# Routed last FFN: each slot's result scattered to its token's row, and plain loads in place of the gathers

**Trace summary.** One profiled execution on the slowest core, in us unless ns is written; L12 is line 12 of the kernel. 1 busy time (PEld: TensorE's weight loads), 2 busy tenths in 40 slices (PEclk: granted clock), 3 DMA queues, 4 the chain that ended last, 5 costly groups with the idle time before them and its releaser, 6 DMA issues.

```text
span 741.5 us, 11215 instructions; the slowest of 8 cores (730.9 to 741.5 us)
## 1 busy us (share of the span) xinstructions
PE 611.5 (82%) x3718; PEld 441.8 (60%) x3718; DVE 433.9 (59%) x903; ACT 379.0 (51%) x704; POOL 284.0 (38%) x255
## 2 busy tenths in 40 slices
PE   5799979999799986767999999777767298998970
PEld 3566537878466543354676667455444287897860
DVE  5877745251578832266757475889899434333432
ACT  4587776452477753554555455658333033443430
POOL 4155741100100003436764566226886705225014
PEclk9999999999589979999999899979896589999995
DMA  2221400000000008000000000390000201111001
GB/s 66 72 78 30 126 17 2 0 1 1 1 2 3 2 13 238 0 1 1 0 1 0 1 0 1 113 284 11 1 5 4 79 8 40 58 41 40 16 28 51
DMA packets 36664, 26.60 MB, mean 36 GB/s; under 512 B 4801, under 2 KB 34802, under 8 KB 36610
## 3 DMA queue, kind: packets, MB, share of 16 engines
q1 hardware_dynamic: 35586, 23.79, 11.3%
q0 software_dynamic: 1024, 2.10, 0.9%
HBM read 20.25 MB, written 5.51 MB: 35 GB/s over the span
## 4 chain that ended last, share of the span: by engine, by line
PE 61%; DVE 14%; POOL 8%; issue 6%; ACT 6%; DMA 2%; another core or an unknown queue 1%; SPq 1%; POOLq 0%; DVEq 0%; ACTq 0%
PE banks L1505 10%; PE banks L1538 6%; PE banks L1993 5%; PE banks L1785 5%; PE banks L1362 5%; PE banks L1415 4%; PE banks L1374 3%; PE banks L1398 3%; PE banks L1969 2%; DVE neg_max L2152 2%; POOL early_r L707 2%; PE banks L2015 2%; POOL mid L835 2%; DVE max L2553 2%; POOL sorted L716 1%
## 5 line engine op out<-in xcount | busy, mean ns | idle before, releaser
L2152 DVE TENSOR_REDUCE neg_max<-banks 128x4 f32<-128x1024 f32 x64 | 78.3, 1224 | 30.5 <-PE banks L1374 21.2
L821 POOL TENSOR_TENSOR early<-early 128x512 f32<-128x512 f32 (+1 forms) x48 | 70.9, 1501 | 45.3 <-DVE early L2409 32.7
L1505 PE MATMUL banks<-xTr,early_r 128*128 128x512 f32 (+1 forms) x304 | 81.7, 413 | 3.7 <-ACT early L1146 2.2
L1505 PEld LDWEIGHTS banks<-xTr,early_r 128*128 128x128 f32 (+1 forms) x304 | 55.0, 186 | 24.0 <-issue 4.7
L919 ACT ACTIVATE early<-banks 128x1024 f32<-128x1024 f32 x64 | 64.9, 1014 | 6.6 <-PE banks L1398 6.1
L2416 DVE TENSOR_TENSOR early_r<-early,wg_upper 128x512 fp32r<-128x512 f32 (+2 forms) x52 | 45.3, 876 | 38.0 <-ACT wg_upper L1155 37.9
L1362 PE MATMUL banks<-xT,aug 128*128 128x256 f32 x192 | 56.0, 421 | 2.2 <-ACT xT L883 1.3
L1374 PE MATMUL banks<-k_p,q_p 64*128 64x256 f32 (+1 forms) x256 | 35.1, 354 | 14.1 <-DVE neg_max L2152 10.5
L688 POOL TENSOR_TENSOR rstd<-mv,epsc 128x2 f32<-128x2 f32 x8 | 1.7, 214 | 115.0 <-DVE mv L2181 115.0
L1374 PEld LDWEIGHTS banks<-k_p,q_p 64*128 64x128 f32 (+1 forms) x256 | 21.3, 203 | 35.8 <-issue 17.4
L2635 DVE TENSOR_TENSOR mid<-banks,mid 128x256 f32<-128x256 f32 x30 | 12.7, 425 | 50.1 <-ACT mid L1276 44.0
(11 more groups left out here) (302 smaller groups left out, 1598.9 us busy)
## 6 DMA issues: line engine op xcount, KB each, us to landing
early<-in_L_ffn_h_wT SPq DMA_DIRECT2D x8, 256.0 KB, 2.9
early<-in_L_ffn_W SPq DMA_DIRECT2D x2, 1024.0 KB, 7.3
early<-in_L_ffn_Wg SPq DMA_DIRECT2D x2, 1024.0 KB, 12.5
early<-in_L_ffn_Wl SPq DMA_DIRECT2D x2, 1024.0 KB, 13.6
sorted<-max SPq DMA_DIRECT2D x2, 960.0 KB, 8.0
aug<-sorted SPq DMA_DIRECT2D x6, 320.0 KB, 3.5
result<-mid SPq DMA_DIRECT2D x30, 64.0 KB, 1.5
mid<-in_L_ffn_Wg SPq DMA_DIRECT2D x1, 1408.0 KB, 7.1
```

The lines of the kernel that those rows point to most:

```text
L821: pool.tensor_tensor(h, h, share2[0:n, j % 2, :], op=ALU.mult).then_inc(s["scaled"], 1)
L1505: ins = pe.matmul(to, w[a], x[:, b, :], start=(k == 0), stop=(k == 2))
L2152: dve.tensor_reduce(neg_max[:, g % 2, :, 2 * pair:2 * pair + 2].rearrange("p q b -> p b q"), banks[:, 2:4, :].rearrange("p b (q n) -> p b ...
```

**Old kernel.**

- time, median of 3 runs: 744.98 us (744.6 to 746.35)
- profiled execution, span of its slowest core (core 1): 741.5 us
- spans of the 8 cores: 730.9 to 741.5 us
- busy, core 1: PE (matmuls): 611.5 us (82%)
- busy: DVE / ACT / POOL: 433.9 / 379.0 / 284.0 us
- mean granted TensorE clock, core 1: 0.915
- first slot's matmul starts, last slot's result evacuated: about 592 us, 719.93 us

**Computes.**

```python
def _L3_ffn_ref(x, Wgate, bgate, W1, b1, W2, b2, Wg, bg, Wl, bl, W3, b3):
    E, H, F, K = (8, 128, 256, 2)
    gout = x @ Wgate + bgate
    topv, topi = jax.lax.top_k(gout, K)
    topw = jax.nn.softmax(topv, axis=-1)
    combine = jnp.sum(jax.nn.one_hot(topi, E, dtype=x.dtype) * topw[..., None], axis=-2)
    x1 = jnp.einsum('bsh,ehf->bsef', x, W1) + b1
    x2 = jnp.einsum('bsh,ehf->bsef', x, W2) + b2
    z = x1 * x2
    g = jnp.einsum('bsef,efg->bseg', z, Wg) + bg
    o = g * jax.nn.sigmoid(g) * (jnp.einsum('bsef,efg->bseg', z, Wl) + bl)
    y = jnp.einsum('bsef,efh->bseh', o, W3) + b3
    return jnp.einsum('bse,bseh->bsh', combine, y)
...
x = _layernorm(x + _L3_attn_ref(x, ...), axis=-1)
x = _layernorm(x + _L3_ffn_ref(x, ...), axis=-1)
```

**Change tried.**

- The results of the slots no longer go to `result3` in slot order. Each slot's 128 rows are scattered by one indirect DMA of GpSimd (`put_y`), each row to the row of its token and choice; rows of a slot that hold no token carry an id past the bound and are left out. That is 30 indirect DMAs in place of 30 plain stores and 16 indirect gathers.
- After the last slot of a half four plain loads of SyncE (`take_y`) fetch the results, already in the order of the tokens.
- So that each slot knows where its rows belong, a sorted row is one number longer (ROW3 = 129 in place of 128): its last number is the id of the row. ScalarE copies each half's rows into a buffer `xw` (`keep_rows`, 128 partitions x 1,024 numbers), and the sort sends them from there. Some small buffers of earlier layers now share one region with `xw`.
- The sort of the second half comes at slots 4 to 7 in GpSimd's order, not at slots 8 to 11, and the selection rows (`select`) are made 6 slots ahead.
- The first half's layer norm is split: its sums at m = NS + 9 = 24 and its rows at m = NS + 12 = 27 of VectorE's slots.

```diff
@@ -132,8 +134,11 @@
-    aw = [sb(f"aw{n}", [P, 3, P]) for n in range(4)]
-    wo = [sb(f"wo{n}", [P, P]) for n in range(3)]
+    spare = sb("spare", [P, 11 * P])
+    aw = [sb("aw0", [P, 3, P]), sb("aw1", [P, 3, P]), spare[:, 0:3 * P].rearrange("p (a n) -> p a n", a=3), sb("aw3", [P, 3, P])]
+    wo = [spare[:, (3 + n) * P:(4 + n) * P] for n in range(3)]
+    xw = spare[:, 0:2 * TPI * ROW3].rearrange("p (k t c) -> p k t c", k=2, t=TPI)
+    ids = sb("ids", [P, 2 * TPI + 1])
     wg_upper0 = sb_r("wg_upper0", [P, E3, I3])
@@ -153,12 +158,10 @@
-    u1 = sb("u1", [P, 4, RANK])
-    v1 = sb("v1", [P, P])
+    u1, u2 = (spare[:, n * P:(n + 1) * P].rearrange("p (c r) -> p c r", c=4) for n in (6, 8))
+    v1, v2 = (spare[:, n * P:(n + 1) * P] for n in (7, 9))
     b1 = sb("b1", [P, 4])
-    u2 = sb("u2", [P, 4, RANK])
-    v2 = sb("v2", [P, P])
-    b2 = sb("b2", [1, P])
+    b2 = spare[0:1, 10 * P:11 * P]
@@ -332,7 +335,7 @@
     stage3 = aug_flat[:, 0:BIASES]
-    slots3 = aug_flat[:, 0:NS * P].rearrange("p (s c) -> p s c", s=NS)
+    slots3 = aug_flat[:, 0:NS * ROW3].rearrange("p (s c) -> p s c", s=NS)
     bias_rows = [xTr[:, :, :].rearrange("p a n -> p (a n)"), k3[1][:, 0, 0:P]]
@@ -347,8 +350,9 @@
     whose_all = [small[:, 304 + i * NS:304 + (i + 1) * NS] for i in range(STEPS)]
-    sorted3 = [nc.dram_tensor(f"sorted{i}", (NS * P, P), F32, kind="Internal").ap() for i in range(STEPS)]
-    result3 = [nc.dram_tensor(f"result{i}", (NS * P, P), F32, kind="Internal").ap() for i in range(STEPS)]
+    sorted3 = [nc.dram_tensor(f"sorted{i}", (NS * P, ROW3), F32, kind="Internal").ap() for i in range(STEPS)]
+
+    result3 = [nc.dram_tensor(f"result{i}", (2 * TOK, P), F32, kind="Internal").ap() for i in range(STEPS)]
@@ -574,10 +579,10 @@
             if g == 11:
-                sp.wait_ge(zeros_ready, 1)
+                sp.wait_ge(zeros_ready, 2)
                 for i in range(STEPS):
                     sp.dma_start(sorted3[i].rearrange("(s p) c -> p s c", p=P),
-                                 max3[:, 0:P].rearrange("p (a c) -> p a c", a=1).broadcast_to([P, NS, P])).then_inc(slots_zeroed, 16)
+                                 max3[:, 0:ROW3].rearrange("p (a c) -> p a c", a=1).broadcast_to([P, NS, ROW3])).then_inc(slots_zeroed, 16)
             if g == 12:
@@ -616,30 +621,34 @@
-        def take_slots(i, first, last):
-
-            if i == 0:
-                sp.wait_ge(*of("b_lower", 2))
+        def take_slots(i, g):
+
             sp.wait_ge(s["sorted"], 16 * 2 * TPI * (i + 1))
-            for g in range(first, last):
-                if i:
-                    sp.wait_ge(*of("xt_full3", (i - 1) * NS + PER * (g + 1)))
-                sp.dma_start(slots3[:, PER * g:PER * (g + 1), :],
-                             sorted3[i].rearrange("(s p) c -> p s c", p=P)[:, PER * g:PER * (g + 1), :]).then_inc(s[f"landed{g}"], 16)
-
-        def keep_y(n):
-
-            i, k = divmod(n, NS)
-            sp.wait_ge(*of("y_evac", n + 1))
-            sp.dma_start(result3[i][k * P:(k + 1) * P, :], y3[:, n % 4, :]).then_inc(s[f"y_stored{n % 4}"], 16)
-
-        take_slots(0, 0, NS // PER)
-        for n in range(SLOTS):
-            keep_y(n)
-            if n == 9:
-                take_slots(1, 0, 2)
-            if n == 12:
-                take_slots(1, 2, NS // PER)
+            if i:
+                sp.wait_ge(*of("xt_full3", (i - 1) * NS + PER * (g + 1)))
+                for q in range(4):
+                    sp.wait_ge(s[f"y_stored{q}"], 16 * kept((i - 1) * NS + PER * (g + 1), q))
+            sp.dma_start(slots3[:, PER * g:PER * (g + 1), :],
+                         sorted3[i].rearrange("(s p) c -> p s c", p=P)[:, PER * g:PER * (g + 1), :]).then_inc(s[f"landed{g}"], 16)
+
+        def take_y(i):
+
+            for q in range(4):
+                sp.wait_ge(s[f"y_stored{q}"], 16 * kept((i + 1) * NS, q))
+            if i:
+                sp.wait_ge(*of("summed", i * 2 * TPI))
+            for h in range(2):
+                for k in range(2):
+                    a = (k * TPI + 2 * h) * P
+                    sp.dma_start(yg3[:, k, 2 * h:2 * h + 2, :],
+                                 result3[i][a:a + 2 * P, :].rearrange("(t p) c -> p t c", p=P)).then_inc(s[f"gathered{h}"], 16)
+
+        sp.wait_ge(*of("b_lower", 2))
+        for i in range(STEPS):
+            for g in range(NS // PER):
+                take_slots(i, g)
+        for i in range(STEPS):
+            take_y(i)
@@ -712,22 +721,20 @@
             pool.wait_ge(*of("index", i + 1))
+            pool.wait_ge(s["rows_ready"], i + 2)
             for k in range(2):
                 pool.indirect_dma_start(sorted3[i][:, :], bass.IndirectOffsetOnAxis(index[:, i, k, t:t + 1], 0),
-                                        xres[:, i * TPI + t, :], None).then_inc(s["sorted"], 16)
+                                        xw[:, k, t, :], None).then_inc(s["sorted"], 16)
...
             s = sems["f3"]
-            def gather(i, t):
-                if t == 0:
-                    for q in range(4):
-                        pool.wait_ge(s[f"y_stored{q}"], 16 * kept((i + 1) * NS, q))
-                    if i:
-                        pool.wait_ge(*of("summed", i * 2 * TPI))
-                for k in range(2):
-                    pool.indirect_dma_start(yg3[:, k, t, :], None, result3[i][:, :],
-                                            bass.IndirectOffsetOnAxis(index[:, i, k, t:t + 1], 0)).then_inc(s[f"gathered{t // 2}"], 16)
+            def put_y(n):
+                i, k = divmod(n, NS)
+                pool.wait_ge(*of("y_evac", n + 1))
+                pool.indirect_dma_start(result3[i][:, :], bass.IndirectOffsetOnAxis(slots3[:, k, P:ROW3].bitcast(U32), 0),
+                                        y3[:, n % 4, :], None, bounds_check=2 * TOK - 1, oob_is_err=False)\
+                    .then_inc(s[f"y_stored{n % 4}"], 16)
@@ -739,15 +746,16 @@
+            for n in range(SELECTED):
+                select(n)
             for n in range(SLOTS):
-                if NS > n >= 8 and n - 8 < TPI:
-                    sort(1, n - 8)
-                if NS + 7 <= n < NS + 7 + TPI:
-                    gather(0, n - NS - 7)
-                select(n)
-            inverse_std(s, 0)
-            for t in range(TPI):
-                gather(1, t)
+                put_y(n)
+                if 0 <= n - 4 < TPI:
+                    sort(1, n - 4)
+                if n + SELECTED < SLOTS:
+                    select(n + SELECTED)
+                if n == NS + 7:
+                    inverse_std(s, 0)
             inverse_std(s, 1)
@@ -1212,6 +1220,15 @@
+        def keep_rows(i):
+
+            s = sems["f3"]
+            act.wait_ge(*W(sems["a3"], "x_done", i, TPI, TPI))
+            if i:
+                act.wait_ge(s["sorted"], 16 * 2 * TPI)
+            act.copy(xw[:, :, :, 0:P], xres[:, i * TPI:(i + 1) * TPI, :].rearrange("p (a t) c -> p a t c", a=1)
+                     .broadcast_to([P, 2, TPI, P])).then_inc(s["rows_ready"], 1)
+
         def attn3():
@@ -1234,6 +1251,7 @@
                         take_xT(*after("a3", i))
+                        keep_rows(0)
                     if more:
@@ -1303,6 +1321,8 @@
                     router_tanh(1)
+                if m == 2:
+                    keep_rows(1)
                 if m >= 2:
@@ -1953,7 +1973,7 @@
                     pe.wait_ge(*of("y_evac", n - 4))
-                pe.transpose(bank[4][:, 0:P], slots3[:, k, :], ident[:, :]).then_inc(s["xt_full3"], 1)
+                pe.transpose(bank[4][:, 0:P], slots3[:, k, 0:P], ident[:, :]).then_inc(s["xt_full3"], 1)
@@ -2098,12 +2118,20 @@
                 dve.bn_aggr(mv[:, t, :], stats[:, t, :]).then_inc(s["agg"], 1)
-            if meanwhile:
-                meanwhile()
+
+        def norm_rows(s, i, src=r):
+
             dve.wait_ge(*W(s, "rstd_ready", i, 2, 2))
...
                                   ALU.subtract, ALU.mult).then_inc(s["x_done"], 1)
+
+        def layer_norm(s, i, meanwhile=None, src=r):
+
+            norm_sums(s, i, src)
+            if meanwhile:
+                meanwhile()
+            norm_rows(s, i, src)
@@ -2217,6 +2245,8 @@
                             .then_inc(setup_done, 1)
+                        dve.wait_ge(zeros_ready, 1)
+                        dve.tensor_copy(max3[:, P:ROW3].bitcast(U32), ids[:, 2 * TPI:2 * TPI + 1]).then_inc(zeros_ready, 1)
                         for loaded in x_loaded:
@@ -2576,6 +2606,8 @@
             values(0)
+            dve.tensor_copy(xw[:, :, :, P:ROW3].bitcast(U32), ids[:, 0:2 * TPI].rearrange("p (k t a) -> p k t a", k=2, t=TPI))\
+                .then_inc(sems["f3"]["rows_ready"], 1)
             for i in range(STEPS):
@@ -2637,7 +2669,7 @@
                 for h in range(2):
-                    dve.wait_ge(s[f"gathered{h}"], (i + 1) * 16 * TPI)
+                    dve.wait_ge(s[f"gathered{h}"], (i + 1) * 16 * 2)
                     for k in range(2):
@@ -2668,7 +2700,10 @@
                     combine(0)
```

(15 more changed lines are left out.)

**Outcome.** Run time went up by 0.92%.

The changed kernel is slower, 1.0092 times the kernel before, 95% interval 1.0065 to 1.0119 (753.07 against 747.57 us, medians of 12 runs each). Ratios leave out disturbed runs, in which the cores of a die show a lower granted clock and longer spans, while medians don't. The profiled execution's slowest core, core 3, spans 748.1 us where the slowest before spanned 741.5. The clock differs little: the mean granted TensorE clock is 0.911 on that core, against 0.915.

The account below looks back on a forecast made before the run. The prediction took the slots to be bound by TensorE with its evacuations, with nothing computing behind the last. Its terms, -6.3 + 0.3 + 1.0 + 0.2 = -4.8 us, gave 740.2 us, range 734.5 to 747.

Parts of the forecast that it names:

- a tail 6.3 us shorter: Kernel's end: last evacuation to the sum takes 6.7 us in place of 13.6; some 0.6 us of it comes back.
- small costs within the slots: Beside the slots: first half's norm 0.3 us, ScalarE's copies 1.0 in all, longer sorted rows 0.2.
- longer sorted rows 0.2: Last network: sorted rows made one number longer were to cost 0.2 us.
- the first half's norm (0.3): VectorE's slots: the norm moves there from the idle tail; estimated 0.3 us, as VectorE idles for part of each slot.
- ScalarE's two copies of the rows (0.5 each): ScalarE, last network: copying each half's rows was estimated to cost 0.5 us per copy.
- single ones fit into the slack: GpSimd beside the slots: 38 indirect DMAs in place of 16, spread one for each slot, were taken to fit the slack.
- the strongest way to a slower kernel: Beside the slots: 22 more indirect DMAs at 0.43 us each lose 9.4 us, about 749.5 us; slower overall had chance 0.16.

**Why the prediction was wrong.**

**What was forecast.** Faster, 740.2 us from 744.98, by a tail 6.3 us shorter and small costs within the slots; measured 1.0092 times slower (753.07 against 747.57 us).

**The main cause.** To give each sorted row its id, the change makes the rows 129 numbers long, 516 bytes, and so changes an old transfer that the last network doesn't seem to touch: the filling of 1.98 MB of DRAM, issued in the first attention, 500 us before the rows are used. With 516-byte rows it ran at about 90 GB/s in place of 280 and landed in 20.3 us in place of 8.0. The row maxima of the first attention, which TensorE needs at once, were issued behind it, and TensorE stood idle for them for 15.1 us where it had been 1.1 (means of eight cores). That one transfer's rows made 516 bytes long in the kernel before, with all else as it was, cost 2.05% (760.82 against 744.74 us, interval of the ratio 1.0141 to 1.0269); the changed kernel with that one transfer issued later, where nothing waits behind it, was about 1% faster than the kernel before (medians 739.67 against 745.42 us, interval of the ratio 0.9819 to 0.9978).

**The step that failed: "longer sorted rows 0.2".** The prediction priced the longer rows only where the last network moves them, and took it that the change acts only there. It left out the filling, whose longer rows made TensorE wait 14.0 us more. Within the last network the longer rows did stay cheap: the load ahead of the slots took 3.31 us against 3.10, and the sort's last scatter landed in 2.75 us against 2.24. The slots start 14.0 us later, and the wait alone is 14.0 us longer, so no further loss stands out ahead of them. The diff showed the filling's width change too, and the page of before had its price: 960 KB twice in the queue of the row maxima, landing in 8.0 us. Nothing in the trace of before showed that four bytes more would cost it two thirds of its rate; that it sat ahead of transfers that TensorE waits for was there to be read, since TensorE already waited 1.1 us behind it. The Trainium skill, in "DMA: Bandwidth & Descriptors", Specifications, asks for at least 512 bytes in a transfer for full rate, below which it says the engine reads, modifies and writes. No run here tried rows under 512 bytes. The runs show that length isn't enough: 512-byte rows in place ran at 280 GB/s, but 516-byte rows ran at 90 to 130, and 512-byte rows that start 4 bytes off at 80.

**The tail: right in sum, by two errors that cancel.** Forecast: one scatter, its landing and plain loads in 6.7 us in place of 13.6, of which 0.6 comes back since both quarters of the sum now come together, -6.3 us. Measured from the last result copy to the end: 15.6 us in place of 21.9, -6.3 us on the mean of the cores. The slowest cores show the parts. The way to the sum took 5.9 us, 0.8 less than forecast (the loads took 2.42 us where 3.1 were allowed). From the start of the sum to the end took 9.5 us where the kernel before took 7.9 from its second quarter's sum, so 1.5 came back and not 0.6; 1.3 of it are the first quarter's sums, 738.65 to 739.98 us. That the total fits to 0.1 us is luck.

**The slots: near in sum, other terms inside.** Forecast +1.3 us for the first half's norm (0.3) and ScalarE's two copies of the rows (0.5 each); the slots took 1.5 us more. VectorE's timeline in the changed kernel shows the norm's sums between two slots' products, and its rows' scaling likewise:

```profile
709.29 0.86 DVE L2116 BATCH_NORM_STATS2 stats<-r 128x6 f32<-128x128 f32 x4
710.20 0.18 DVE L2120 BATCH_NORM_AGGREGATE mv<-stats 128x2 f32<-128x6 f32 x1
...
710.53 0.42 DVE L2656 TENSOR_TENSOR mid<-banks,mid 128x256 f32<-128x256 f32 x1
714.21 0.42 DVE L2656 TENSOR_TENSOR mid<-banks,mid 128x256 f32<-128x256 f32 x1 [0.94 <-ACT mid L1282]
...
720.57 1.11 DVE L2126 TENSOR_SCALAR xres<-r,mv,rstd 128x128 f32<-128x128 f32 x4
```

ScalarE's timeline has the second half's copy, 1.06 us long, and TensorE's the wait behind it:

```profile
619.54 1.06 ACT L1229 COPY spare<-xres 128x1024 f32<-128x1024 f32 x1
```

```profile
620.91 0.30 PE L1976 MATMUL banks<-ident,aug 128*128 128x128 f32 x1 [0.22 <-ACT mid L1306]
```

No run took the terms apart, but the starts of the slots' transposes, means of the eight cores of one execution each, show where the 1.5 us lie. Up to the ninth step from slot to slot, with the copy among them, +0.6. In the stretch with the second half's sort, +1.8 (2.8 us over an even pace of 3.69 us a slot, in place of 1.0). Where the first half's gathers ran in the kernel before, -0.9, as they are gone. At the norm, less than 0.1. The first half's copy, ahead of the slots, has no cost that stands out. So the copies and the norm came to about half of what was forecast, and the sort and the gathers, which the sum left out, made up the rest.

**One indirect DMA for each slot: single ones are free, runs of them are not.** The prediction held that single ones fit into the slack, and named as the strongest way to a slower kernel that each of the 22 more costs 0.43 us, 9.4 us in all, a time of 749.5. The kernel did come out slower, but not by this mechanism. GpSimd's timeline at slots with one scatter each, then TensorE's at the same slots:

```profile
661.47 1.05 POOL L735 DMA_INDIRECT result<-mid,aug  x1 [1.98 <-ACT mid L1306]
...
665.13 1.05 POOL L735 DMA_INDIRECT result<-mid,aug  x1 [1.94 <-ACT mid L1306]
...
668.81 1.05 POOL L735 DMA_INDIRECT result<-mid,aug  x1 [1.96 <-ACT mid L1306]
```

```profile
661.13 0.27 PE L1976 MATMUL banks<-ident,aug 128*128 128x128 f32 x1
664.82 0.27 PE L1976 MATMUL banks<-ident,aug 128*128 128x128 f32 x1
668.50 0.27 PE L1976 MATMUL banks<-ident,aug 128*128 128x128 f32 x1
```

The slots follow each other by 3.69 us with a scatter in each, just as in the kernel before where GpSimd issued none (644.45 to 648.13 us, 3.68). On this core, within the changed kernel's slots, TensorE stands idle for more than 1 us only in those that also hold the second half's sort, where GpSimd issues three in a row (its timeline, then TensorE's):

```profile
642.03 1.05 POOL L735 DMA_INDIRECT result<-mid,aug  x1 [1.37 <-ACT mid L1306]
643.35 0.96 POOL L726 DMA_INDIRECT sorted<-spare,aw  x1 [0.27 <-issue]
644.57 0.96 POOL L726 DMA_INDIRECT sorted<-spare,aw  x1 [0.27 <-issue]
```

```profile
641.38 0.30 PE L1976 MATMUL banks<-ident,aug 128*128 128x128 f32 x1 [1.34 <-ACT mid L1306]
...
652.14 0.30 PE L1976 MATMUL banks<-ident,aug 128*128 128x128 f32 x1 [1.85 <-ACT mid L1306]
```

These idle times are much what they were on core 1 of the kernel before, 1.51 and 1.90 us. They understate the price: there the slots of the sort took 5.6 us over an even pace of 3.69 us a slot, and not 3.4. After the idle time the mean granted clock was 0.60 from 632 to 636 us, mostly the lower level of 1.2 GHz. In the changed kernel, core 3, it is 6.5 us. And more cores pay: the sort's stretch took 3.7 to 6.5 us over the even pace on four cores of the changed kernel, and over 1.5 us on one of the kernel before. With only the filling moved later it struck four cores again (4.1 to 6.5 us). Against this stand the first half's gathers, which cost core 1 of the kernel before 3.8 us and which the change takes out:

```profile
671.43 0.30 PE L1956 MATMUL banks<-ident,aug 128*128 128x128 f32 x1 [1.01 <-ACT mid L1288]
...
677.68 0.30 PE L1956 MATMUL banks<-ident,aug 128*128 128x128 f32 x1 [2.13 <-ACT mid L1288]
```

So the indirect DMAs beside the slots cost about 1 us more in all, on the mean of the cores, and not 9.4. That three in a row in place of two are the reason wasn't tried.

**What to carry to other kernels.**

When a change makes a row in DRAM a little longer, find every transfer that touches that tensor, wherever in the program it is issued, above all bulk writes, and ask what is queued behind each. Then either issue the bulk write where nothing waits behind it (here that alone turned 0.9% slower into 1.0% faster), or keep the written rows at their old length and places, for example with the four-byte id in a tensor of its own, which no run here tried. A transfer that was nearly hidden, with a wait of 1.1 us behind it, is the one to look at first when its cost may grow.

**What the runs showed of the hardware.**

- Bulk writes from SBUF to DRAM lose rate by four bytes: 512-byte rows in place about 280 GB/s, 516-byte rows at multiples of 1,024 about 130, 516-byte rows back to back about 90, 512-byte rows that start 4 bytes off about 80 (the second and the last from one execution each). Loads of 516-byte rows hardly lose (3.31 us for 322.5 KB against 3.10 for 320).
- Small transfers issued behind such a write wait for it: row maxima issued from 89.1 us on were there for TensorE at 109.35.
- The same 30 slots took 119.2 us on some cores and 128.8 on another in one execution of the kernel before, and 119.7 to 127.3 in the changed kernel. In both, the longest ones hold stretches in which GpSimd issues two or three indirect DMAs in a row and TensorE idles. In each of the six profiled executions the cores that lost more than 1.1 us there all lie on one die, cores 0 to 3 or cores 4 to 7. Why stays open.
